# A decoder block on one core: norm weights two iterations ahead, down weights decoded in the finishing stage

**Profiler page.** How to read it: one execution, slowest core, us unless ns; L and a number is a source line. 1 busy time by engine, 2 the same in 40 slices (tenths; PEclk the granted TensorE clock), 3 DMA queues, 4 the chain that set the end, 5 groups by cost and what they waited for, 6 DMA issues and landing times.

```text
span 1257.2 us, 13428 instructions
## 1 busy us (share of the span) xinstructions
PE 951.1 (76%) x4522; PEld 495.2 (39%) x4572; DVE 821.0 (65%) x1507; ACT 574.1 (46%) x946; POOL 301.3 (24%) x288
## 2 busy tenths in 40 slices
PE   6922533531332489998998999999899899989997
PEld 6921211210121244443453444444345344444443
DVE  5698746585569867767768776785876766753111
ACT  0047655542444474355545546545544542642220
POOL 2006622210130213312321331331232133121220
PEclk9999776775665699999999999999999999999999
DMA  9964442323211101120020002002001000100000
GB/s 335 386 138 148 159 134 63 101 92 137 85 52 49 33 18 33 45 78 13 1 84 17 1 26 76 1 13 80 9 1 51 17 1 26 43 0 26 9 1 34
DMA packets 50388, 82.28 MB, mean 65 GB/s; under 512 B 13909, under 2 KB 15061, under 8 KB 50320
## 3 DMA queue, kind: packets, MB, share of 16 engines
q1 hardware_dynamic: 42512, 68.78, 16.4%
q0 software_dynamic: 7808, 12.64, 3.6%
HBM read 77.15 MB, written 14.71 MB: 73 GB/s over the span
## 4 chain that ended last, share of the span: by engine, by line
PE 27%; DVE 21%; ACT 15%; issue 11%; POOL 1%; DMA 1%; SPq 0%; DVEq 0%; ACTq 0%; POOLq 0%
PE psum L1566 5%; PE psum L1564 5%; PE psum L1565 5%; DVE hidden L1185 4%; PE psum L1548 3%; PE psum L1549 3%; PE psum L1551 3%; ACT L1393 2%; PE psum L1584 2%; DVE sum_v L1144 2%; ACT silu L1393 2%; DVE kt L1152 2%; ACT inverse L1378 2%; DVE shared_u L1202 1%; ACT L1378 1%
## 5 line engine op out<-in xcount | busy, mean ns | idle before, releaser
L1548 PE MATMUL psum<-xh,w_gu_h 128*128 128x512 f16 x704 | 273.1, 388 | 38.9 <-DVE hidden L1185 35.6
L1549 PE MATMUL psum<-xlo,w_gu_h 128*128 128x512 f16 x704 | 273.0, 388 | 0.0
L1084 POOL TENSOR_TENSOR hidden_l<-hidden,hidden_h 128x512 f16<-128x512 f32 x88 | 108.9, 1237 | 399.2 <-ACT hidden_h L1397 399.2
L1551 PE MATMUL psum<-xh,w_gu_l 128*128 128x512 f16 x704 | 184.2, 385 | 0.0
L1185 DVE SCALAR_TENSOR_TENSOR hidden<-psum,kd,silu 128x512 f32<-128x512 f32 x88 | 65.5, 745 | 153.6 <-ACT silu L1393 153.6
L1397 ACT ACTIVATE hidden_h<-hidden 128x512 f16<-128x512 f32 x88 | 55.4, 630 | 199.4 <-DVE hidden L1185 199.4
L1566 PE MATMUL psum<-w_d,hidden_l 128*128 128x512 f16 x352 | 133.4, 379 | 1.5
L1564 PE MATMUL psum<-w_d,hidden_h 128*128 128x512 f16 x352 | 133.4, 379 | 0.0
L1565 PE MATMUL psum<-w_d,hidden_h 128*128 128x512 bf16 x323 | 122.4, 379 | 0.0
L1548 PEld LDWEIGHTS psum<-xh,w_gu_h 128*128 128x128 f16 x704 | 69.7, 99 | 130.4 <-DVE hidden L1185 46.8
L1551 PEld LDWEIGHTS psum<-xh,w_gu_l 128*128 128x128 bf16 x704 | 70.2, 100 | 87.7 <-issue 8.0
(11 more groups left out here) (293 smaller groups left out, 1674.0 us busy)
## 6 DMA issues: line engine op xcount, KB each, us to landing
arena<-in_x SPq DMA_DIRECT2D x8, 1024.0 KB, 14.7
arena<-in_xT SPq DMA_DIRECT2D x8, 1024.0 KB, 14.6
x_ring<-in_x SPq DMA_DIRECT2D x8, 1024.0 KB, 5.9
vT<-in_ctx SPq DMA_DIRECT2D x32, 256.0 KB, 2.7
out<-hidden SPq DMA_DIRECT2D x32, 256.0 KB, 2.0
slot_rows<-arena SPq DMA_DIRECT2D x8, 768.0 KB, 4.4
w_d<-in_Wd SPq DMA_DIRECT2D x6, 512.0 KB, 13.5
w_d<-in_Wg SPq DMA_DIRECT2D x2, 1024.0 KB, 10.3
```

The source lines that it names most:

```text
L1084: pool.tensor_tensor(hl[:, j, :], h[:, j % 2, :], hh[:, j, :], ALU.subtract).then_inc(hl_ready, 1)
L1548: pe.matmul(bank(2 * b + n), p.w_gu_h[:, k, a], xh[:, k, :], start=(k == 0), stop=False)
L1549: pe.matmul(bank(2 * b + n), p.w_gu_h[:, k, a], xlo[:, k, :], start=False, stop=False)
L1551: mm = pe.matmul(bank(2 * b + n), p.w_gu_l[:, k, a], xh[:, k, :], start=False, stop=(k == KH - 1))
```

**Starting point.**

| stretch, us | DVE busy | PE busy | ACT busy | PE clock | what runs |
|---|---|---|---|---|---|
| 150 to 200 | 23.94 of 50 | 17.63 | 28.82 | 0.67 | experts |
| 200 to 250 | 28.16 of 50 | 24.75 | 32.40 | 0.72 | experts |
| 250 to 300 | 42.04 of 50 | 15.52 | 15.74 | 0.66 | last experts, decoding |
| 300 to 320 | 6.23 of 20 | 0.00 | 4.92 | 0.50 | start of the finishing stage |
| 320 to 380 | 34.94 of 60 | 21.78 | 32.85 | 0.67 | filling (sum of three stretches) |
| 380 to 420 | 38.62 of 40 | 10.10 | 17.30 | 0.50 | filling (sum of two stretches) |
| 900 to 1200 | 175.39 of 300 | 287.83 | 127.20 | 0.99 | steady rounds |

**Reference program.**

```python
x = x + moe(layernorm(x))        # 8 experts, top 2, at most 384 slots each, plus a shared expert
x = x + wkv(decay, first, layernorm(x), ctx)   # a recurrence over the 256 steps of each sequence
x = x + ffn(layernorm(x))        # 4-bit weights, hidden size 1408, RMS norm of the result

def _bitlinear(x, w, nw):        # each expert uses it twice: with (Ng, Wg), then with (Nd, Wd)
    xn = _rmsnorm(x, nw, BIT_EPS)
    return act_quant(xn) @ weight_quant(w)      # 8-bit rows, ternary weights

def _mlp(x, wg, wd, ng, nd):
    g, u = jnp.split(_bitlinear(x, wg, ng), 2, axis=-1)
    return _bitlinear(jax.nn.silu(g) * u, wd, nd)

def _ffn(x):
    gate, up = jnp.split(x @ dequant_fp4(gate_up_packed, gate_up_scales).T, 2, axis=-1)
    y = (jax.nn.silu(gate) * up) @ dequant_fp4(down_packed, down_scales).T
    return y / jnp.sqrt(jnp.mean(y * y, axis=-1, keepdims=True) + EPS)
```

**Modification.** The sync engine asks for the first norm weights of expert r + 4 and the second ones of expert r + 3 in iteration r, ahead of the store of expert r. The vectors of the finishing stage (shared norm weights, decay, bonus) are loaded in the mixture stage, into buffers that live through both stages. The decoding of the down weights moves from the mixture stage to VectorE's program of the finishing stage: the split of the scales before its first iteration, the four quarters in iterations -3 to -1, the tail in iteration -1. Their words and scales are loaded there behind the first load of x, into memory that later holds the hidden values. The quota of the gate and up pieces changes from 3, 3, 2 in iterations 4, 5, 6 to 2, 2, 2.

```diff
 sync engine, mixture stage
-                sp.wait_ge(gained, ST)
-                for m in range(sets.FRONT, sets.N - 1):
-                    sets.sp_load(sp, m)
-                for e in range(E):
-                    if live(e + 2):
-                        gain_of_up(e + 2)
-                        gain_of_down(e + 2)
-                    store(e)
-                    if e == 1:
+                sp.dma_start(p.gain_up[:, :], t["sNg"].unsqueeze(0).to_broadcast([P, H])).then_inc(p.gains_in, 16)
+                sp.dma_start(p.gain_down[:, :], t["sNd"].unsqueeze(0).to_broadcast([P, F])).then_inc(p.gains_in, 16)
+                with nc.allow_non_contiguous_dma(reason="columns of 4 bytes"):
+                    sp.dma_start(p.decay[:, :], ...).then_inc(p.vec_in, 16)
+                    sp.dma_start(p.bonus[:, :], ...).then_inc(p.vec_in, 16)
+                for r in range(-2, E):
+                    if r + 4 < E:
+                        gain_of_up(r + 4)
+                    if 2 <= r + 3 < E:
+                        gain_of_down(r + 3)
+                    if r == -2:
+                        for m in range(sets.FRONT, sets.N - 1):
+                            sets.sp_load(sp, m)
+                    if live(r):
+                        store(r)
+                    if r == 1:
                         sets.sp_load(sp, sets.N - 1)
-                    if e == 5:
-                        sp.wait_ge(decoded, dec.GATE_UP_STEPS)
-                        sp.dma_start(dec.low[:, 0:5 * H], t["d_scale_rows"]).then_inc(w_in, 16)
-                        sp.dma_start(dec.words[:, 0:5 * H // 2], t["d_words"]).then_inc(w_in, 16)
 VectorE, mixture stage
-                chunks += [d_split] + [lambda n=n: dec.down(dve, kdec, n) for n in range(4)]
-                chunks += [lambda part=part: dec.down_tail(dve, kdec, part) for part in range(2)]
-                quota = {-2: 1, -1: 1, 0: 1, 1: 0, 2: 0, 3: 0, 4: 3, 5: 3}
+                quota = {-2: 1, -1: 1, 0: 1, 1: 0, 2: 0, 3: 0, 4: 2, 5: 2, 6: 2}
 finishing stage
                 load_x(0)
-                (loads of gain_up, gain_down, decay, bonus)
+                sp.dma_start(dec.low, t["d_scale_rows"]).then_inc(p.w_in, 16)
+                sp.dma_start(dec.words, t["d_words"]).then_inc(p.w_in, 16)
 VectorE, finishing stage
+                    if i == -2:
+                        dec.down(dve, kdec, 1)
+                    if i == -1:
+                        dec.down(dve, kdec, 3)
                     for step in range(KI):
...
                     if live(f):
                         mean(f, 0)
+                    if i == -3:
+                        dec.down(dve, kdec, 0)
+                    if i == -2:
+                        dec.down(dve, kdec, 2)
                     if live(n):
                         shared_qT(n, 0)
                         shared_qT(n, 1)
...
                             low(w, 2 * m - 1)
+                        if i == -1 and m == 2:
+                            dec.down_tail(dve, kdec, 0)
+                            dec.down_tail(dve, kdec, 1)
...
                 dve.wait_ge(vec_ready, 6)
+                dve.wait_ge(p.w_in, 64)
+                dec.split(dve, kdec, 1, 5 * H)
                 for i in range(-3, R + 1):
                     iteration(i)
 ScalarE, finishing stage: gate(g, j)
+                    if g == 0 and j == 0:
+                        act.wait_ge(p.decoded, dec.GATE_UP_STEPS + dec.DOWN_STEPS)
```

More of the change, by code:

```diff
@@ L153, with __init__ @@
     GATE_UP_STEPS = 3 + 4 * 5
[L155 to L163, removed]
+    DOWN_STEPS = 3 + 4 * 5 + 8 + 3
+    def __init__(self, z, p, words, low, high, mag, sgn):
+        self.z, self.p, self.lift = z, p, p.scale_lift
+        self.words, self.low, self.high, self.mag, self.sgn = words, low, high, mag, sgn
     def split(self, dve, k, which, cols):
@@ L242, in build_mixture @@
         onehot = tail.bitcast(BF16).rearrange("p (a n q) -> p a n q", a=2, n=NT)
+        xg = sb("xg", [P, RING, ST, H], F32)
         cols = [a[:, 0:NT * S].bitcast(BF16).rearrange("p (n c s) -> p n c s", n=NT, c=2)
-                for a in (dec.mag, dec.sgn)]
-        xg = sb("xg", [P, RING, ST, H], F32)
+                for a in (dec.mag, xg[:, RING - 1, :, :].rearrange("p j h -> p (j h)").bitcast(I32))]
         nr = sb("nr", [P, RING, ST, 2], F32)
@@ L295, in build_mixture @@
         x_in, xT_in = [sem(f"mix_x_in{s}") for s in range(XS)], [sem(f"xT_in{s}") for s in range(XS)]
-        w_in, small_in, gate_ready = sem("w_in"), sem("small_in"), sem("gate_ready")
+        w_in, small_in, gate_ready = p.w_in, sem("small_in"), sem("gate_ready")
         made, maxed, step, const = sem("made"), sem("maxed"), sem("step"), sem("const")
@@ L304, in build_mixture @@
         shifted, expd = sem("shifted"), sem("expd")
-        decoded = sem("decoded")
         gain_up_in = [sem("gain_up_in0"), sem("gain_up_in1")]
@@ L384, in _ @@
                 gain_of_down(1)
-                sp.wait_ge(gained, ST)
-                for m in range(sets.FRONT, sets.N - 1):
-                    sets.sp_load(sp, m)
-                for e in range(E):
-                    if live(e + 2):
-                        gain_of_up(e + 2)
-                        gain_of_down(e + 2)
-                    store(e)
-                    if e == 1:
+                sp.dma_start(p.gain_up[:, :], t["sNg"].unsqueeze(0).to_broadcast([P, H])).then_inc(p.gains_in, 16)
+                sp.dma_start(p.gain_down[:, :], t["sNd"].unsqueeze(0).to_broadcast([P, F])).then_inc(p.gains_in, 16)
+                with nc.allow_non_contiguous_dma(reason="columns of 4 bytes"):
+                    sp.dma_start(p.decay[:, :], t["decay"].rearrange("(k p) -> p k", p=P)).then_inc(p.vec_in, 16)
+                    sp.dma_start(p.bonus[:, :], t["bonus"].rearrange("(k p) -> p k", p=P)).then_inc(p.vec_in, 16)
+                for r in range(-2, E):
[9 more added lines that the diff above has]
+                    if r == 1:
                         sets.sp_load(sp, sets.N - 1)
-                    if e == 5:
-                        sp.wait_ge(decoded, dec.GATE_UP_STEPS)
-                        sp.dma_start(dec.low[:, 0:5 * H], t["d_scale_rows"]).then_inc(w_in, 16)
-                        sp.dma_start(dec.words[:, 0:5 * H // 2], t["d_words"]).then_inc(w_in, 16)
                 for s in stored:
@@ L466, in _ @@
                 k = Chain(dve, step)
-                kdec = Chain(dve, decoded)
+                kdec = Chain(dve, p.decoded)
                 def statistics(g):
@@ L983, in build_finish @@
         q2T = sb("shared_q2T", [P, G, KF, P], BF16)
-        gain_up = sb("gain_up", [P, H], F32)
-        gain_down = sb("gain_down", [P, F], F32)
+        gain_up, gain_down, decay, bonus = p.gain_up, p.gain_down, p.decay, p.bonus
         sf = sb("shared_factors", [P, 12, G], F32)
-        decay = sb("decay", [P, KH], F32)
-        bonus = sb("bonus", [P, KH], F32)
+        flat = lambda a, first, count: a[:, :, :].rearrange("p k n -> p (k n)").bitcast(I32)[:, first:first + count]
+        words, scales = 5 * H // 2, 5 * H // 2
+        dec = Decoder(z, p, flat(hh, 0, words), flat(hh, words, scales).bitcast(F16), flat(hl, 0, scales).bitcast(F16),
+                      flat(hl, scales, 3 * H // 2), flat(hl, scales + 3 * H // 2, 3 * H // 2))
         lift = sb("lift", [P, 2, KH], F32)
@@ L992, in build_finish @@
         na, nx = Norm(z, sb, sem, "norm_k", 1.0), Norm(z, sb, sem, "norm_x", X_SCALE)
-        vec_in, vec_ready, cleared, gains_in = (
-            sem("vec_in"), sem("vec_ready"), sem("rows_cleared"), sem("gains_in"))
+        vec_in, gains_in = p.vec_in, p.gains_in
+        vec_ready, cleared = sem("vec_ready"), sem("rows_cleared")
         combined, combining = sem("combined"), sem("combining")
@@ L1345, in iteration @@
                             combine(s, m + 1)
+                kdec = Chain(dve, p.decoded, dec.GATE_UP_STEPS)
                 k = Chain(dve, vec_ready, 2)
@@ L1668, in __init__ @@
         self.rstd, self.shift, self.r_bit = (self.norms[:, :, n] for n in range(3))
+        self.scale_lift = sb("scale_lift", [P, 2], F32)
+        self.gain_up = sb("gain_up", [P, z.H], F32)
+        self.gain_down = sb("gain_down", [P, z.F], F32)
+        self.decay = sb("decay", [P, z.KH], F32)
+        self.bonus = sb("bonus", [P, z.KH], F32)
+        sem = self.stage_semaphores()
+        self.w_in, self.decoded, self.gains_in, self.vec_in = sem("w_in"), sem("decoded"), sem("gains_in"), sem("vec_in")
         self.slot_rows = nc.dram_tensor("slot_rows", (z.SLOTS, z.H), F32).ap()
@@ L1680, in for_mixture @@
         self.token_of = sb("token_of", [P, z.SLOTS // P], U32)
+        self.words = sb("words", [P, z.I], I32)
+        self.low = sb("scale_low", [P, 2 * z.I], F16)
+        self.high = sb("scale_high", [P, 2 * z.I], F16)
+        self.mag = sb("magnitude", [P, z.I], I32)
         self.arena = sb("arena", [P, z.NT * z.H], F32)
@@ L1691, in decoder_block @@
```

(2 more changed lines are left out.)

**Predicted.** VectorE was taken to set the expert stage's pace, with 44.0 us idle before the norm-weight multiplication. Terms: 1259 - 35 - 8 - 5 + 8 = 1219 us; predicted 1220 us, range 1205 to 1238 us.

**Effect.** The kernel now needs 3.0% less time.

The changed kernel takes 1219.69 us (median of 4 runs, 1219.06 to 1224.59) against 1258.25 us of the kernel before. The ratio is 0.9702 with a 95% interval of 0.9673 to 0.9731.

The account below looks back on a forecast made before the run.

Parts of the forecast that it names:

- What the early request gives back: Expert stage: norm weights requested two iterations ahead remove 44.0 us of VectorE idle time, less 9 us for the next expert's chain: minus 35 us.
- 8 us at the end: End of the expert stage: without down-weight decoding after the last expert's rows, it can end near 293 us: minus 8 us.
- 5 us inside: Inside an expert-stage iteration: down-weight decoding that takes 6.4 us from 274.04 us moves out: about minus 5 us.
- The start of the finishing stage: Vectors are ready, but the split waits for scales and words and takes 3.3 us; first multiplication some 13 us in: plus 1 us.
- The quarters: Finishing stage: four quarters of down-weight decoding fall into VectorE idle gaps, the first before the shared copy: plus 2 us.
- The tail: Finishing stage: the 6 us rest of down-weight decoding falls where VectorE is nearly always busy: plus 5 us.
- The rival that did not hold: TensorE chain at half clock sets the 44 us, and 21.7 us of decoding plus late words lie exposed: 1272 us; slower 0.02.

**Why the forecast was right.**

The forecast was 1220 us, within 1205 to 1238 us; measured were 1219.69 us.

**Main cause.** The kernel before asked for the norm weights of an expert right behind the store of an earlier one, 0.42 us after it in the sync engine's queue, and VectorE then stood idle until they landed: 44.0 us in five waits. With only the request moved in front of the store, the kernel took 1227.35 us against 1259.21 us, 31.9 us less. With everything else of the change and the request left late it took 1254.02 us, and 44.6 us of idle time were back. So the early request is the cause of some five sixths of the gain of 38.6 us.

The Trainium skill ("DMA: Bandwidth & Descriptors", section "Anatomy of one DMA — SWDGE (gpsimd) path") says that a semaphore wait happens on the issuing sequencer before the transfer is dispatched. The trace agrees: the wait for the rows of an expert held up both the store and the norm weights behind it, and the request left 0.42 us after the store (245.64 and 245.22 us).

**What the early request gives back.** The forecast took 9 us off the 44 us, for the chain of the next expert through SiLU. Measured up to the last multiplication by the norm weights: waits for SiLU of 7.0 us, and for the squares of 3.5 us, which were not foreseen, 10.5 us in all. Up to there the saving is 34.42 us, forecast 35. The agreement is closer than the terms behind it. The forecast gave no share to the new quota, which moves one decoding piece of 1.6 us out of iteration 4; with the early request alone and the old quota the multiplication stood at 220.41 us and the saving up to there was 30.95 us. With the new quota it stood at 216.94 us in the changed kernel, but at 219.70 us in an execution that ran the same program up to there. So the quota gave between 0.7 and 3.5 us, and that the total came so near to 35 is in part luck.

**The end of the expert stage.** Forecast were 8 us at the end, since the last expert's rows were done while VectorE still decoded, and 5 us inside, 13 in all. Measured are 45.29 - 34.42 = 10.87 us from the last multiplication up to the start of the finishing stage; with the late request left in place that stretch was 9.97 us shorter than before. The 8 us at the end were right: from the last expert's rows to the finishing stage it took 12.72 us before and 4.08 us after, 8.64 us less. The 5 us inside were mis-sized: from the last multiplication to those rows it took 37.44 us before (251.36 to 288.80 us) and 35.21 us after (216.94 to 252.15 us), 2.2 us less. There less decoding stood between, but the waits for SiLU grew by 2.4 us. Together the two were 2 us too large.

**The start of the finishing stage.** Forecast was plus 1 us, measured 12.24 against 13.06 us to the first shared multiplication, so minus 0.8 us. The vectors are there at once, and the split waits for the words until 8.9 us into the stage. With the vectors loaded in this stage again the words landed at 11.6 us and the multiplication came 2.7 us later (one execution). So the reasons given were right and the size was 1.8 us off; the early load pays for most of the split's 3.3 us.

**The quarters and the tail.** The quarters of the down weights' decoding were forecast to lie in gaps of VectorE, at 2 us in all. The first delayed the copy behind it by 0.07 us. Over all four the lead on the kernel before went from 46.11 us (314.58 against 268.47 us, first shared multiplication) to 45.35 us (408.20 against 362.85 us, the last one ahead of the tail): they cost 0.8 us. The tail, the rest of this decoding, was forecast at 5 us, as VectorE is nearly always busy there. It costs 6.1 us, all of it: without it the distance between the work around it fell from 7.30 to 1.20 us, and the kernel took 1214.57 us.

**Sum.** Measured in the traces: -34.4 - 10.9 - 0.8 + 0.8 + 6.1 = -39.2 us; the span is 39.9 us less. Of the 0.7 us between them 0.3 us were gained between the last quarter and the tail (the lead was 45.66 us in front of the tail, 433.63 against 387.97 us) and 0.3 us behind the tail (39.56 us, then 39.9 us at the end). Forecast: -35 - 13 + 1 + 2 + 5 = -40 us. The errors of the parts (0.6, 2.1, -1.8, -1.2, +1.1 us) cancel, so the total is closer than its terms; the one that was most off is the gain at the end of the expert stage, by its part of 5 us inside an iteration.

**The rival that did not hold.** The forecast's strongest way to a slower kernel was that the 44 us are really set by the chain through TensorE at half clock. It would have left the iterations at 20 to 28 us. They shrank from 22.4 us (187.17 to 209.59 us) to 15.9 us (165.50 to 181.35 us) for the same expert's step, and the granted clock between 150 and 200 us was 0.73 after 0.67, between the levels of 1.2 and 2.4 GHz and little changed. Another rival, that two iterations of lead are needed, fell too: with the request one iteration ahead, but in front of the last store before the weights are needed, the kernel took 1221.28 us, at the same ratio to the kernel before (0.9702).

**What to carry to other kernels.**

Look at what stands in front of a small load in its queue: a store that waits for the end of an iteration makes every request behind it late by that wait, and here moving the request in front of it was worth 31.9 us, while a second iteration of lead was worth nothing that the runs can show. Work that is moved into another stage was nearly free where VectorE had gaps for it: four quarters of about 3 us cost 0.8 us together, a tail of 6.1 us in a dense stretch cost 6.1 us. A piece of work inside a wait is free only as long as the wait is there; when the wait is taken out, deal such pieces anew.

**What was not expected of the hardware.**

- The four vectors are 388 KB in all, and in front of the scales and words they delayed the split by 2.7 us. Most of it is the issue of the requests and not their transfer: the sync engine spent 0.43 to 0.68 us on each of the four, also on decay and bonus of 2 KB each, so that the words were asked for 2.3 us later in the stage; from request to use it was only 0.4 us more. In the stretch of 255 to 275 us the trace has 1191 packets under 512 bytes in place of 144, as decay and bonus are loaded as columns of 4 bytes. The Trainium skill ("DMA: Bandwidth & Descriptors", "Specifications") gives 512 bytes as the least transfer for full rate; in this trace what the small packets and the 384 KB cost beyond the issue of their requests is no more than the 0.4 us.
- One request behind the shared expert's matrices (1.5 MB, issued 1.5 us ahead of it) took from 177.59 us to 187.17 us until its weights were used, 9.6 us, while the four behind only a store took 5.1 to 5.7 us (the last from 245.64 to 251.36 us). That is the longest of the five waits, 15.16 us: the request was late, and its landing was slow as well.
